# Four graph layers on eight cores: a new order of steps, rings of six tiles, row sums from a column of ones, small sums also on GpSimd

## The diff under test

DEEP goes from four to six tiles. Layer 2 no longer sums its exponentials on ScalarE: `wh` has a 129th column of ones, which makes the row sums come out of the matmul, and the reciprocal is taken from there. The differences of the split of y0 and the addition of y2 in layer 3 may run on GpSimd. Two constraints of the plan are gone (the relation masks no longer follow the statistics, and layer 3 of the first graph is no longer held behind layer 2 of the second). The first stretch of matmuls on zeros has 10 in place of 7, and in the last layers they fill every planned pause. All starts and many engines are searched anew.

```diff
-DEEP, SCORE_BANKS = 4, 3
+DEEP, SCORE_BANKS = 6, 3
...
-    "split_rest": {VECTOR: 0.36}, "split_lo": {VECTOR: 0.36}, "rel_masks": {VECTOR: 0.6}, "relout_out": {VECTOR: 0.45},
+    "split_rest": {VECTOR: 0.36, GPSIMD: 0.8}, "split_lo": {VECTOR: 0.36, GPSIMD: 0.8}, "add3": {VECTOR: 0.35, GPSIMD: 0.85}, "rel_masks": {VECTOR: 0.6}, "relout_out": {VECTOR: 0.45},
...
-    "pv2": {VECTOR: 0.5}, "pv3_out": {VECTOR: 0.66}, "block_stats": {VECTOR: 0.75}, "block_norm": {VECTOR: 0.27},
+    "pv2": {VECTOR: 0.5}, "pv3_out": {VECTOR: 0.55}, "block_stats": {VECTOR: 0.75}, "block_norm": {VECTOR: 0.27},
...
-WARMING = 7
-HELD = 3
+WARMING = 10
...
+END_ROOM = 0.25
+END_STAGES = "h3", "targets3", "turn", "sum3", "pv3T"
...
-            add("rel_masks", b, r, ("rel_masks", b, r - 1) if r else None, ("rel", 0, (r, PARTS - 1)) if b else last0, ("stats", b, (1, 0)))
+            add("rel_masks", b, r, ("rel_masks", b, r - 1) if r else None, ("rel", 0, (r, PARTS - 1)) if b else last0)
...
-                held_back = ("mask", 1, (2, 1, 0, C - 1)) if b == 0 and c >= HELD else None
-                mask = add("mask", b, tile, target_rows[h], mask, held_back)
+                mask = add("mask", b, tile, target_rows[h], mask)
...
-                norm(b, 5, c // BLOCKS, *outs[-BLOCKS:])
+                norm(b, 5, c // BLOCKS, add("add3", b, c // BLOCKS, *outs[-BLOCKS:]))
...
-            if fill and gap > WARM_GAP and not turned and free_at > 0:
+            ending = b == BATCH - 1 and stage in END_STAGES and (stage != "turn" or n[0] == 3)
+            if ending:
+                bank_free = end["evac", turned[-2][1], turned[-2]] + HOP
+                fill = math.ceil((start[step] - max(free_at, bank_free) - END_ROOM) / WARM_COST)
+                if fill > 0:
+                    order.append((TENSOR, "warm", 0, (len(turned), fill)))
+            elif fill and gap > WARM_GAP and not turned and free_at > 0:
...
 STARTS = [      # hundredths of a us; the first four stacked scores, and the last step of the plan
-    4533, 4555, 4673, 4893 ... 19500
+    4416, 4438, 4508, 4578 ... 19393
 ENGINES = (     # searched anew too
...
+        def split_rest(engine, b, half):
+            rows = chunks_of(half)
+            engine.wait_ge(y0_hi[b][half], 1)
+            if b:
+                engine.wait_ge(y0_lo[b - 1][half], 1)
+            engine.tensor_tensor(y0_rest[:, rows], y0[:, rows], y0_parts[:, 0, rows], ALU.subtract)\
+                .then_inc(y0_diff[b][half], 1)
...
+        def add3(engine, b, half):
+            rows = chunks_of(half)
+            for c in range(C)[rows]:
+                engine.wait_ge(*gat_taken(b, f"pv3T{c}"))
+            engine.tensor_tensor(t_s[b][:, rows], t_s[b][:, rows], y2[b][:, rows], ALU.add).then_inc(added3[b], 1)
...
+                pool.wait_ge(lo_ready, 2)
+                pool.wait_ge(parts_stored, 16 * 2 * 3)
+                for b in range(BATCH):
+                    nc.gpsimd.memset(wh[b][:, :, P:], 1.0).then_inc(augmented, 1)
...
-                    ins = nc.tensor.matmul(ps[:, 0:P], probsT[:, t % TURNED_DEEP, cj, :], wh[b][:, cj, :],
+                    ins = nc.tensor.matmul(ps[:, 0:P + 1], probsT[:, t % TURNED_DEEP, cj, :], wh[b][:, cj, :],
...
-                                         bias=masked[:, t % DEEP, N:N + 1], scale=-1.0, accum_out=den[tile[1]][:, col:col + 1]).then_inc(exp_done, 1)
+                                         bias=masked[:, t % DEEP, N:N + 1], scale=-1.0, **summed).then_inc(exp_done, 1)
...
-                dve.wait_ge(exp_done, NUMBER[2, b, 0, c] + 1)
-                link(nc.vector.reciprocal(rden[b][:, c:c + 1], den[b][:, c:c + 1]))
+                ps, read = gat_take(b, f"sum2{c}")
+                link(nc.vector.reciprocal(rden2[b][:, c:c + 1], ps[:, P:P + 1]))
                 linked()
-                ps, read = gat_take(b, f"sum2{c}")
-                nc.vector.scalar_tensor_tensor(t_s[b][:, c, :], ps[:, 0:P], rden[b][:, c:c + 1],
+                nc.vector.scalar_tensor_tensor(t_s[b][:, c, :], ps[:, 0:P], rden2[b][:, c:c + 1],
                                                y1[b][:, c, :], ALU.mult, ALU.add).then_inc(read, 1)
```

More of the change, by code:

```diff
@@ L7 @@
+import math
 from contextlib import ExitStack
@@ L382 @@
 STARTS = [
[55 rows of a table removed]
[55 rows of a table added]
 ]
 ENGINES = (
-    "gvvvvtvtststsvtvtvtvstsvstsvstsvststtvstsvstsvstsvstvtstvstsvstsvstvvststtvstsvstsvstvvstststvstsvst"
-    "svstvvstvttvstsvstsvstsvstvtstvstsvstvvstsvststtvstvvstsvstsvstststvtstvvvgvgtstvtsttvvvgvvgvgsvsvtv"
-    "tstvvvgvgtstvtsttvvvgvvgvgsvsvvvvvttttttsttttttsttttttsttttttsttvvgvttvvgvvgtstststvtvsststvvsststvv"
-    "gvvsststvvsststvvgvtstvtstvtstststsvsstvvsstvvsstsvsstststvvsstsvsstvvsstvvsstvtstvvgvvsstsvsstvvsst"
-    "vvsstststvvsstsvsstsvsstvvsstvtstvvgvggvtsvsvtsvsvtvtvststvststvstvtvststtvststvststvststvstststvsts"
-    "tvststvststvststtvststvststvstvtvstststvststvststvstvtvststtvststvststvststvstvtstvstvtvststvststvst"
-    "vttvstvtvststvststvstststvtstvvvgvgtstststtvvvgvvgvgsvsvtvtstvvvgvgtstststtvvvgvvgvgsvsvvvvvttttttvt"
-    "tttttvttttttvttttttvttvvgvttvvgvvtstststvtvsstvtvvsstvtvvgvvsststvvsststvvgvtstvtstvttttsvsstvvsstvv"
-    "sstvvsstvtstvvsstvvsstvvsstvvsstvtstvvgvvsstvvsstvvsstvvsstvtstvvgvvsstvvsstvvsstsvsstststvvgv"
+    "gvvvvtstvtstsvtvtvtvstsvstsvstsvststtvstsvstsvstsvstststvstsvstsvstsvststtvstsvstvvstsvstvtstvstsvst"
+    "vvstsvstvttvstsvstsvstsvstvtstvstsvstvvstsvstvttvstsvstsvstsvstststvtstvvvgvgtststvttvvvgvvgvgsgsgtv"
+    "tstvvvgvgtstststtvvvgvvgvgsvsvvvvvttttttsttttttvttttttsttttttsttvvgvttvvgvvgtstvtstvtvsststvvsststvv"
+    "gvvsststvvsststvvgvtstvtstvtstststsvsstvvsstvvsstvvsstststvvsstsvsstvvsstvvsstststvgvgvvsstsvsstvvss"
+    "tvvsstststvvsstvvsstsvsstsvsstvtstvgvgvggvtsvsvtsvsvtvtvststvstvtvststvststtvststvststvststvstststvs"
+    "tstvststvststvstvttvststvststvststvstststvststvststvstvtvststtvststvstvtvstvtvstvtstvstvtvststvststv"
+    "ststtvstvtvststvstvtvstststvtstvvvgvgtstststtvvvgvvgvgsgsgtvtstvvvgvgtstststtvvvgvvgvgsvsvvvvvtttttt"
+    "vttttttsttttttvttttttvttvvgvttvvgvvtstvtstvtvsstvtvvsststvvgvvsstvtvvsststvvgvtstvtstvttttsvsstvvsst"
+    "vvsstvvsstvtstvvsstvvsstvvsstvvsstvtstvvvgvvsstvvsstvvsstvvsstvtstvvgvvsstvvsstvvsstsvsstststvvgv"
 )
@@ L536, in build @@
         targets = [s.rearrange("p (h j) -> p h j", j=N) for s in (stack_f, wide_f)]
-        scratch = sb("scratch", [P, 5 * N])
+        scratch = sb("scratch", [P, 5 * N + C])
         qk_rest = scratch[:, 0:2 * N].rearrange("p (s i) -> p s i", s=2)
         parts = scratch[:, 2 * N:5 * N].bitcast(bf16).rearrange("p (s q i) -> p s q i", s=2, q=3)
-        gat_s = [scratch, sb("gat_s", [P, 5 * N])]
-        wh, h3, y2 = ([s[:, k * N:(k + 1) * N].rearrange("p (c d) -> p c d", c=C) for s in gat_s] for k in range(3))
-        y2T, pv3_s = ([s[:, k * N:(k + 1) * N] for s in gat_s] for k in (3, 4))
+        gat_s = [scratch, sb("gat_s", [P, 5 * N + C])]
+        wh = [s[:, 0:N + C].rearrange("p (c d) -> p c d", c=C) for s in gat_s]
+        h3, y2 = ([s[:, k * N + C:(k + 1) * N + C].rearrange("p (c d) -> p c d", c=C) for s in gat_s] for k in (1, 2))
+        y2T, pv3_s = ([s[:, k * N + C:(k + 1) * N + C] for s in gat_s] for k in (3, 4))
         bias0 = each("bias0_", [P, C, N], bf16)
@@ L550, in build @@
         probsT = sb("probsT", [P, TURNED_DEEP, C, P])
-        negmax, den = sb("negmax", [P, TILES0]), each("den_g", [P, T2 + T3])
-        rden0, rden = sb("rden0", [P, C, H0]), each("rden_g", [P, T2 + T3])
+        negmax, den = sb("negmax", [P, TILES0]), each("den_g", [P, T3])
+        rden0, rden = sb("rden0", [P, C, H0]), each("rden_g", [P, T3])
+        rden2 = each("rden2_", [P, T2])
         ctx_s = sb("ctx_s", [P, H0 // G0, N])
@@ L594, in build @@
         y0_hi, y0_diff, y0_mid, y0_lo = by_half("y0_hi"), by_half("y0_diff"), by_half("y0_mid"), by_half("y0_lo")
-        stored = sem("stored")
+        stored, added3 = sem("stored"), sems("added3")
         dve_chain = sem("dve_chain")
@@ L651, in den_column @@
         def den_column(tile):
-            layer, _b, h, c = tile
-            return c if layer == 2 else T2 + c * H3 + h
+            _layer, _b, h, c = tile
+            return slice(c * H3 + h, c * H3 + h + 1)
         def chunks(t):
@@ L673, in ln_rows, with split_lo @@
             return ln_out[b][c // BLOCKS], n * BLOCKS + c % BLOCKS + 1
+        def split_rest(engine, b, half):
[5 more added lines that the diff above has]
+                .then_inc(y0_diff[b][half], 1)
+        def split_lo(engine, b, half):
+            rows = chunks_of(half)
+            engine.wait_ge(y0_diff[b][half], 1)
+            engine.wait_ge(y0_mid[b][half], 1)
+            engine.tensor_tensor(y0_parts[:, 2, rows], y0_rest[:, rows], y0_parts[:, 1, rows], ALU.subtract)\
+                .then_inc(y0_lo[b][half], 1)
+        def add3(engine, b, half):
+            rows = chunks_of(half)
+            for c in range(C)[rows]:
```

(49 more changed lines are left out.)

## The computation

```python
# x (16, 512, 128) f32, adj (16, 512, 512) int32; every layer ends in layernorm(x + layer(x))
# layer 0: transformer block, 8 heads of 16, masked by adj | adj.T | eye, feed-forward of 512
scores = where(allowed, (q * scale) @ k.T, -inf)
x = ln(x + (softmax(scores) @ v) @ Wo.T + bo, ln1);  x = ln(x + relu(x @ W1.T + b1) @ W2.T + b2, ln2)
# layer 1: relational sum, R = 4
y = sum_r ((adj == r) @ x) @ weight[r] + bias
# layer 2: graph attention, one head
e = leaky_relu(s1[:, None] + s2[None, :], 0.2)
h = softmax(where(adj > 0, e, -9e15)) @ (x @ W)
# layer 3: graph attention, four heads of 32
h = (x @ W.T + b).reshape(N, 4, 32)
out = softmax(where(adj == 1, leaky_relu(l_src + l_dst, 0.2), -9e15)) @ h     # for each head
```

## Where the time went without the edit

| | before |
|---|---|
| median time | 201.88 us |
| time of the profiled execution | 201.15 us |
| span of its slowest core | 199.3 us |
| spans of the eight cores | 198.6 to 199.3 us |
| TensorE matmuls busy | 177.4 us (89%) |
| VectorE busy | 170.0 us (85%) |
| ScalarE busy | 154.6 us (78%) |
| GpSimd busy | 47.2 us (24%) |

### Its profile

One profiled execution on the slowest core, in us unless ns is written; L12 is line 12 of the kernel. 1 busy time (PEld: TensorE's weight loads), 2 busy tenths in 40 slices (PEclk: granted clock), 3 DMA queues, 4 the chain that ended last, 5 costly groups with the idle time before them and its releaser, 6 DMA issues.

```text
span 199.3 us, 5243 instructions; the slowest of 8 cores (198.6 to 199.3 us)
## 1 busy us (share of the span) xinstructions
PE 177.4 (89%) x1787; PEld 130.4 (65%) x1787; DVE 170.0 (85%) x534; ACT 154.6 (78%) x321; POOL 47.2 (24%) x72
## 2 busy tenths in 40 slices
PE   6999999999999999999999998699998979367760
PEld 1546665777778888756697896464976858245530
DVE  0188999999898999995577999999998989999984
ACT  2159899989898988853565984079999999999950
POOL 7910099500201212130040143420020032000031
PEclk9999999999999999999999999999999999999995
DMA  4999812489500000000000000000000000000002
GB/s 115 188 172 177 236 53 89 101 141 213 180 2 3 0 3 0 5 2 3 0 2 3 0 0 5 0 0 3 2 0 5 0 3 0 0 26 7 0 3 79
DMA packets 7002, 9.07 MB, mean 46 GB/s; under 512 B 704, under 2 KB 5952, under 8 KB 6976
## 3 DMA queue, kind: packets, MB, share of 16 engines
q1 hardware_dynamic: 4352, 5.71, 11.7%
q0 software_dynamic: 2336, 2.63, 8.6%
q10 hardware_dynamic: 288, 0.39, 0.6%
HBM read 9.52 MB, written 1.31 MB: 54 GB/s over the span
## 4 chain that ended last, share of the span: by engine, by line
PE 63%; DVE 15%; issue 10%; ACT 8%; DMA 2%; POOL 1%; POOLq 0%; DVEq 0%; ACTq 0%
PE tr_ps L866 17%; PE work_ps L1002 10%; PE acc_ps L879 8%; PE work_ps L982 5%; PE scores_ps L911 4%; DVE masked L1340 4%; PE work_ps L971 3%; PE scores_ps L919 3%; DVE probsT L1346 2%; PE work_ps L834 2%; ACT probs L1140 2%; DMA xT_s<-xT_in 2%; DVE stats L1379 2%; ACT probs L1135 2%; ACT masked L1197 2%
## 5 line engine op out<-in xcount | busy, mean ns | idle before, releaser
L866 PE MATMUL tr_ps<-ident,probs 128*128 128x128 f32 x416 | 61.7, 279 | 8.6 <-ACT probs L1140 6.7
L866 PEld LDWEIGHTS tr_ps<-ident,probs 128*128 128x128 f32 x416 | 46.5, 141 | 27.0 <-ACT probs L1140 12.1
L1135 ACT ACTIVATE probs<-masked,negmax 128x512 f32<-128x512 f32 x64 | 44.0, 723 | 3.3 <-DVE negmax L1340 2.2
L765 POOL TENSOR_TENSOR rstd<-mv,half_neg 128x2 f32<-128x2 f32 x23 | 18.3, 796 | 104.9 <-DVE mv L1382 104.7
L1145 ACT ACTIVATE probsT<-tr_ps 128x512 f32<-128x512 f32 x64 | 36.9, 593 | 6.3 <-PE tr_ps L866 5.6
L1340 DVE CUSTOM_DVE_ANT_0 masked<-scores_ps,bias 128x512 f32<-128x512 f32 x46 | 30.6, 685 | 3.6 <-PE work_ps L911 1.2
L1346 DVE COPY probsT<-tr_ps 128x512 f32<-128x512 f32 x40 | 26.9, 684 | 5.5 <-PE tr_ps L866 5.3
L1140 ACT ACTIVATE probs<-masked 128x512 f32<-128x512 f32 x40 | 28.7, 719 | 0.2
L1002 PE MATMUL work_ps<-wide,y_parts 128*128 128x512 bf16 x96 | 23.3, 379 | 2.0 <-DVE y_parts L1471 1.0
L1197 ACT ACTIVATE masked<-masked,st 128x513 f32<-128x513 f32 x32 | 22.0, 721 | 0.3 <-DVE masked L1340 0.3
L879 PE MATMUL acc_ps<-probsT,V 128*32 128x128 f32 x512 | 16.9, 275 | 0.0
(11 more groups left out here) (223 smaller groups left out, 320.4 us busy)
## 6 DMA issues: line engine op xcount, KB each, us to landing
stack<-parts_d SPq DMA_DIRECT2D x8, 192.0 KB, 7.2
rest_s<-rest_w_in SPq DMA_DIRECT2D x1, 901.0 KB, 9.9
parts_d<-scratch SPq DMA_DIRECT2D x6, 128.0 KB, 1.7
more_s<-more_w_in SPq DMA_DIRECT2D x1, 578.0 KB, 8.3
adj_s<-adj_in POOLq DMA_DIRECT2D x1, 512.0 KB, 9.3
adjT_s<-adjT_in POOLq DMA_DIRECT2D x1, 512.0 KB, 13.9
x_s<-x_in SPq DMA_DIRECT2D x2, 256.0 KB, 9.0
stack<-parts_d SPq DMA_DIRECT2D x4, 128.0 KB, 7.8
```

The lines of the kernel that those rows point to most:

```text
L765: nc.gpsimd.tensor_tensor(rstd[b][:, rows], mv[b][:, rows, 1], half_neg[:, rows], ALU.pow)\
L866: ins = nc.tensor.transpose(tr[t % 2][:, c * P:(c + 1) * P], probs[:, t % DEEP, c * P:(c + 1) * P], ident[:])
L1135: nc.scalar.activation(probs[:, t % DEEP, :], masked[:, t % DEEP, 0:N], ACT.Exp, bias=negmax[:, t:t + 1], scale=-1.0).then_inc(exp_done, 1)
```

## Timing with the edit

The edit saved 1.2% of the run time.

The change makes the kernel faster: 199.46 us median in place of 201.88 us, ratio 0.9877 with a 95% interval of 0.9854 to 0.990. That is 2.4 us; 1.2 us were forecast. The time lies inside the stated range, but the gain is twice the forecast one. Median times are over all executions; ratios and their intervals leave out the few in which a die ran at a lower clock and the kernel took some 20 us longer, one of the five here.

What follows compares the result with a forecast made beforehand. TensorE was taken to bound until about 95 us, ScalarE with VectorE behind 130 us. Terms 0.8 + 0.7 + 0.5 − 0.4 gave about 1.6 us on engines, about 1.2 us in time: 200.7 us, between 199.0 and 202.2.

Steps and rivals of the forecast that it cites:

- Until 95 us the kernel is bound by TensorE: Until about 95 us: TensorE is busy nearly throughout and no matmuls go, so that part can only stay or lose.
- The four exponentials of layer 2 lose their accumulator read: Layer 2, second item: 205 ns saved on each, 0.8 us of ScalarE; as much in the first item, half perhaps hidden.
- Six tiles in place of four: Behind 130 us: the 0.8 and 0.5 us VectorE and ScalarE wait for one another go; counted as 0.5 us.
- Additions and differences moved to GpSimd: Additions of y2 and differences of the split leave VectorE: 1.3 to 2 us, about half counted, 0.7 us.
- the reciprocal of layer 2 behind its sum: Layer 2: the reciprocal waits for its sum, about 0.17 us four times per item, partly on the chain; 0.4 us lost.
- The matmuls on zeros bring nothing at the end: End of the kernel: no gain, because the granted clock is already full to 190 us.
- The way to slower: First stacked scores: if loads land no earlier, TensorE waits and loses 2 us more than it wins, 203.0 us; slower 0.16.

## Review

### Why the prediction was right in direction and too small

The forecast was 200.7 us, a gain of 1.2 us; the gain is 2.4 us (201.88 to 199.46 us).

**The main cause.** The gain has two parts of similar size, an earlier first part and a shorter end. With the starts and engines of all steps put back to the old plan, and the rest of the change kept, the kernel took 200.56 us: 1.1 us of the gain come from the order and 1.4 us (against the 201.97 us that the kernel before took beside it) from the changed steps and rings. The order's part comes from its first 49 us: new order there and old order behind took 199.78 us, old order there and new order behind took 201.17 us. The profiled spans of the median core say the same: the target rows of layer 2 of the second graph start at 150.4 us with the changed steps under the old order and at 148.7 us after the whole change, and from there to the end it takes 48.9 us before the change, 47.9 us with the changed steps under the old order and 48.2 us after the whole change. The forecast had a sum for the second part only, and the first part is what it missed. Nor did that sum come right: it has 1.2 us where 1.4 us were measured, but of its terms only the rings are confirmed, the largest left 0.1 of 0.8 us, and 0.9 of the measured 1.4 us have no cause shown. That the two are near is luck.

**Until 95 us the kernel is bound by TensorE, nothing takes matmuls out, so this part can only stay or lose.** This is the step that failed. Busy time says how much work there is in a stretch, not when the first work can begin, and the row was that of one core. From 30 to 44 us TensorE of the kernel before is busy 14.0 of 14 us on the core whose rows were read, but only 13.0 to 13.7 on the seven others; after the change it is 14.0 on all eight, though from 12 to 30 us it then idles 0.9 us in place of 0.2 us. Before 12 us the order also decides: VectorE waited 2.6 us for layer 0's values on that core and made the mask's bias only then. With the bias ahead, the new order in the first 12 us alone and the rest of the order old, the first exponential comes at 11.1 instead of 11.9 us, the end of the median core 0.95 us sooner, and the time falls from 200.56 to 200.18 us. The new order from 12 to 49 us brings another 0.4 us (to 199.78).

**What the part from 12 to 49 us is.** The stacked operand of layer 0 of the second graph (its queries and keys, split into three parts, stored to DRAM and loaded back) ends in a subtraction on VectorE. This subtraction of two SBUF operands took 1.58 us beside GpSimd and 0.69 us without it, and TensorE paused for it. Holding GpSimd back until it was done, with the new first 12 us, took the time from 200.18 to 199.27 us (the span of the median core only from 197.35 to 197.1 us, so its size is uncertain); this kernel, with the old order in all else, is as fast as the changed one. The same done to the kernel before gave 202.15 against 201.90 us, no gain, because TensorE then waited up to 2.2 us for the loads of the stacked operand. The new order takes both away at once: it writes the parts earlier and so issues the loads at 32.5 instead of 35.2 us. The order of VectorE's own steps has a share in this, which was not measured alone. The Trainium skill, page "SBUF — State Buffer", section "Who interferes with whom", states that a VectorE instruction with two SBUF inputs contends with a GpSimd instruction that reads SBUF, and one with at most one SBUF input, outside the engine's two-port modes, does not. The rows agree: 1.58 against 0.69 us for the subtraction, and beside GpSimd still 0.69 us for the mask with one operand in SBUF and 0.68 us for the copy from PSUM.

**The four exponentials of layer 2 lose their accumulator read, 0.8 us of ScalarE.** Mis-sized. Under the old order the stretch from the target rows of layer 2 of graph 1 to its last leaky step shrinks from 5.4 to 5.1 us, and to its last normalised row from 13.45 to 13.35 us. Of 0.8 us on the engine 0.1 us is left in the stage. The column of ones was not run alone, so what it wins elsewhere is part of what stays open. The sum also has nothing for the first graph, where the text lets half of as much count.

**Six tiles in place of four let VectorE and ScalarE run ahead of each other, 0.5 us.** Right in size: under the old order rings of four took 201.12 and rings of six 200.56 us, 0.56 us. One of the two waits that it named goes, VectorE's for a free buffer (0.5 us with four tiles, none with six); ScalarE's for a mask stays at 0.5 us. It acts at the end: the last exponential stands still at 189.1 us, but the last mask comes at 184.45 instead of 184.9 us and the last reciprocal root over a pair of row blocks at 191.45 instead of 191.85 us, since the last microseconds are VectorE's own chain.

**Additions and differences moved to GpSimd, 0.7 us; the reciprocal of layer 2 behind its sum, 0.4 us against.** Neither was run alone. In the new plan GpSimd takes two additions and four differences; with them back on VectorE and the old order the kernel took 200.56 us, so what the moves bring lies within the 1.1 us of the order, and what the reciprocal costs within the 0.9 us that stay open. From 130 to 190 us VectorE of the slowest core is busy 56.1 us after the change and 56.4 us before.

**The matmuls on zeros bring nothing at the end: the granted clock is full to 190 us already.** The premise held for three of the eight cores, the one whose rows were read among them. From 170 to 180 us the granted clock of the kernel before is 0.66 to 0.83 on the five others, so TensorE was at the 1.2 GHz level for part of it; under the old order with the changed code it is 1.00 on all eight. The last exponential did not move (188.95 and 189.1 us); ScalarE is busy all of the 10 us there. Yet over 39 executions of the kernel before, core spans with a mean granted clock below 0.978 have a median of 199.6 us and those above 0.983 one of 198.8 us, so the late matmuls on zeros may be worth something; they were not run alone. Seven first matmuls on zeros in place of ten took 199.49 us, no difference.

**The way to slower**, TensorE stalling on a stacked operand that lands no earlier, did not come about: its first load is issued 2.7 us earlier, and no core waits for it. The danger was real, as the waits of up to 2.2 us show when only GpSimd was moved.

Left open: 0.9 us in time (0.7 us in the median span over all executions) that the changed steps bring beside the rings, and why the new order behind 49 us costs 0.6 us behind the old first part (201.17 against 200.56 us) and nothing clear of noise behind the new one (199.46 against 199.78 us). The clock from 170 to 180 us goes with the later order: 1.00 on all eight cores wherever the old order stands behind 49 us with the late matmuls on zeros, below 1.00 on seven of eight with the old first part and the new rest and on all eight of the changed kernel. Since the changed kernel is fast all the same, this alone does not explain it.

### What to carry to other kernels

Where engines follow a fixed order, compare the start of the same named steps in both traces on all cores before believing a sum of busy times: a stretch in which the limiting engine is 100% busy can still begin earlier. Look for operations of one kind whose duration varies: one that takes twice as long beside another engine is a wait that the profile counts as busy. When such a wait is removed, ask what stands right behind it; here a transfer did, and on the old kernel moving GpSimd alone won nothing. Matmuls on zeros count as busy and shrink the waits of a profile: take them out before reading a shorter wait as relief.

### What the runs showed of the hardware that was not expected

- VectorE's subtraction of two operands in SBUF, 128 x 512: 0.69 us alone, 0.9 to 1.7 us when GpSimd was adding in SBUF at the same time. The additional time is shown as busy. The Trainium skill, page "SBUF — State Buffer", section "Who interferes with whom", calls it an exclusive hold of a shared port pair, so that the later instruction blocks; the traces show the lengthening, and not which engine held what.
- The new kernel has such places too. One mask of layer 3, which reads two SBUF operands and began at 129.79 us while GpSimd was adding (from 128.48 us, for 1.97 us), took 1210 ns where the median is 684 ns:

```profile
L1376 DVE CUSTOM_DVE_ANT_0 masked<-stack,adj_s x16: 675/684/1210, 129.8 to 163.6; 128x512 f32<-128x512 f32 x16
```

- Cores that run the same program differ in the granted clock. After the change it is 0.66 on four cores and 0.83 on the other four from 170 to 180 us, in spite of the matmuls on zeros; before it is 1.00 on three. On core 5 the products of the sum of one row block took 417 ns instead of 273:

```profile
L915 PE MATMUL acc_ps<-probsT,scratch x32: 417/417/419, 175.7 to 177.2; 128*32 128x128 f32 x32
```
